# Maxima over a head's thirteen key tiles as a tree of elementwise maxima, in an eight-core cross-attention and state-space block

## The chip, the cores and the metric

One Trainium2 chip, 8 cores. Every core runs the same program on one of the eight batch elements; no core talks to another. The metric is the device time in microseconds of the slowest core.

## What is computed

A block of three parts on x of shape (8, 64, 512), in this order: cross-attention to a context of 1601 rows, a state-space mixer, and a routed low-rank layer. The change lies in the first:

```
q = rmsnorm(layernorm(x) @ Wq.T)          # 32 heads of 128
k = rmsnorm(ctx @ Wk.T);  v = ctx @ Wv.T  # 8 key/value heads of 128, each shared by 4 query heads
scores = einsum('bhqd,bhkd->bhqk', q, k) / sqrt(128) + attention_mask
attn   = softmax(scores, axis=-1)         # over the 1601 keys
x = x + einsum('bhqk,bhkd->bhqd', attn, v) reshaped @ Wo.T
```

The softmax needs a value to subtract from the scores of a row before the exponential. The reference takes the row's maximum over the keys.

## The kernel before

**Tiling.** Attention goes through the 8 key/value heads (`U = 8`, called heads below, s = 0 to 7). A head has 256 query columns (4 query heads x 64 rows, `QC`) and 13 key tiles of 128 (`KT`; the last has 65 real keys). Scores lie with the keys on the partitions: `S` is `[128, 2, 13, 256]` in f32 in SBUF, with two slots for two heads. Products of projections and scores are made of three f16 matmuls (high x high, high x low, low x high), so that most tensors exist as a high part, which ScalarE writes, and a low part, which VectorE or GpSimd subtracts.

**A head, by the names of the code.** TensorE's `scores(s, p)` fills PSUM bank `pS` with two key tiles, p = 0 to 6 (p = 6 has one). VectorE's `evacuate(s, p)` (L863) scales them, adds the mask and writes them to `S`; each increments `s_out`, seven times a head. VectorE's `maximum(s)` (L872) then takes one `tensor_reduce` over the 13 tiles, read with a stride of 256 elements, into `mx` (128 partitions x 256). TensorE turns `mx` (`turn_maxima`, L495), VectorE reduces it to `top` (`overall`, L887), TensorE spreads it over the partitions (`spread_maxima`, L501), VectorE subtracts it from `S` in two halves (`subtract`, L894), ScalarE takes exponentials (L719) and their f16 part `p_h` (L725), and GpSimd makes `p_l` from two SBUF operands (`low`, L290). TensorE's `values` multiplies both with the values one head later. GpSimd's `total` (L298 to L310) sums the exponentials of the head before by a tree of its own over `S`, from two SBUF operands each, and `low_squares` (L1020) makes the low part of the keys' squares, again from two SBUF operands.

**The next head's queries and keys.** While head s is scored, TensorE also computes keys `K0` to `K3` of head s + 1 (`keys(i)`, 400 columns each) and two-tile pieces of values. VectorE writes their low parts (`fill`, L818 for keys, L823 for values). The queries of head s + 1 go from `query` on TensorE over ScalarE, VectorE (`query_mean`) and GpSimd (`query_power`) to VectorE's `query_normed(s + 1)` (L843), then to TensorE's `turn_query(s + 1)` (L459), which waits for it, then to `query_high` and `query_low` (L848). `wq_split` (L831) and `w_split` (L808) on VectorE split the weights of later heads, from two SBUF operands.

**What sets the order.** Each engine has one queue and runs it strictly in the order in which the code is written; the order of each is written out by hand in a loop over s, and semaphores tie the engines together. Nothing reorders. On TensorE a head ends: scores(4), scores(5), K2, scores(6), K3, `turn_query(s + 1)`, a piece of values, `values(s - 1, 0)`, `turn_maxima(s)`, `values(s - 1, 1)`, `squares(s + 1)`, `spread_maxima(s)`, a piece of values, `turn_squares(s + 1)`. On VectorE it ends: evacuate(5), low part of K1, evacuate(6), `query_normed(s + 1)`, `maximum(s)`, low parts of K2 and K3, `query_low`, `wq_split`, `overall(s)`, weight splits, `subtract(s, 0)`. In the last head (s = 7) the reduction is cut in two: `first_maxima` (L878) over twelve tiles before evacuate(6), and `last_maxima` (L883) with the thirteenth after it. `query_normed` is absent there.

Of the kernel before, what the change touches and what calls it, by code (L numbers as in the profile page):

```python
# [4 lines left out]
F32 = mybir.dt.float32  # L5
F16 = mybir.dt.float16
ALU = mybir.AluOpType
ACT = mybir.ActivationFunctionType
AX = mybir.AxisListType
# [3 lines left out]
P = 128  # L13
# [5 lines left out]
QC = REP * TOK  # L19
KT = -(-KEYS // P)  # L20
# [33 lines left out]
def wait(eng, sem, value):  # L54

    if value > 0:
        eng.wait_ge(sem, value)
# [78 lines left out]
def value_jobs(s):  # L136

    if s % 2 == 0:
        return [(s // 2, f) for f in range(LEAD_VALUES, VFILLS)]
    return [((s + 1) // 2, f) for f in range(LEAD_VALUES)] if s + 1 < KV_HEADS else []  # L140
# [43 lines left out]
def cross_attention(nc, keep, home, mixer, x, ctxT, maskT, wq, wkv, wo, norm_w):  # L184
    with ExitStack() as ctx:
        def sb(name, shape, dt):
            return ctx.enter_context(nc.sbuf_tensor(name, shape, dt))
# [7 lines left out]
        U = KV_HEADS  # L195
# [10 lines left out]
        S = sb("S", [P, 2, KT, QC], F32)  # L206
# [4 lines left out]
        ql = sb("ql", [P, 2, QC], F16)  # L211
        o_all = sb("o_all", [P, KV_HEADS, QC], F32)
        mx = sb("mx", [P, QC], F32)
        top = sb("top", [P, 2], F32)
        psum_p = sb("psum_p", [P, QC], F32)
        psum_hl = sb("psum_hl", [P, 2, QC], F16)
# [574 lines left out]
        def _(dve):  # L791
# [19 lines left out]
            def fill(job):  # L811
                kind, a, i = job
                n = FILL[job]
                bank = pF[n % 3]
                dve.wait_ge(fill_hi, n + 1)
                if kind == "K":
                    c0, w = CH[i]
                    dve.scalar_tensor_tensor(out=k_l[:, a % 2, c0:c0 + w], in0=bank[:, 0:w], scalar=S_KV / (S_CTX * S_W),  # L818
                                             in1=k_h[:, a % 2, c0:c0 + w], op0=ALU.mult, op1=ALU.subtract).then_inc(fill_lo, 1)
                else:  # L820
                    nt = len(value_tiles(i))
                    rows = P if nt == 2 else TAIL
                    dve.scalar_tensor_tensor(out=v_l[0:rows, a % 2, 2 * i:2 * i + nt, :],  # L823
                                             in0=bank[0:rows, 0:nt * 2 * HD].rearrange("p (t c) -> p t c", c=2 * HD),
                                             scalar=S_KV / (S_CTX * S_W), in1=v_h[0:rows, a % 2, 2 * i:2 * i + nt, :],
                                             op0=ALU.mult, op1=ALU.subtract).then_inc(fill_lo, 1)

            def wq_split(s, half):
                dve.wait_ge(wq_hi, s - WHOLE_QUERIES + 1)
                rows = slice(half * KC // 2, (half + 1) * KC // 2)  # L830
                dve.scalar_tensor_tensor(out=wq_parts[:, 1, rows, :], in0=wq_stage[:, rows, :], scalar=S_W, in1=wq_parts[:, 0, rows, :],  # L831
                                         op0=ALU.mult, op1=ALU.subtract).then_inc(wq_lo, 1)

            def query_mean(s):
                wait(dve, qss_ok, s + 1)
                wait(dve, qrs_ok, s)
                scale = 1.0 if s < WHOLE_QUERIES else S_CTX * S_W
                dve.tensor_scalar(q_ms[:, :], q_ss[:, :], 1.0 / (HD * S_Q * S_Q), EPS * scale ** 2 / (S_Q * S_Q), ALU.mult, ALU.add).then_inc(qms_ok, 1)

            def query_normed(s):  # L840
                wait(dve, qrs_ok, s + 1)
                wait(dve, qt_ok, s)
                dve.tensor_tensor(qs[:, :, :], pq.rearrange("p (j c) -> p j c", j=2),  # L843
                                  q_rs[:, :].unsqueeze(2).to_broadcast([P, 2, HD]), ALU.mult).then_inc(qs_ok, 1)
# [6 lines left out]
            def norms(s):  # L851
                wait(dve, zt_ok, s + 1)
                dve.tensor_scalar(z[:, s % 2, :].rearrange("p (j c) -> p c j", c=4), pQ[:, P:2 * P].rearrange("p (c x) -> p c x", c=4)[:, :, 0:4],  # L853
                                  (S_KV * S_Q) ** 2 * HD * EPS, None, ALU.add).then_inc(z_ok, 1)

            def evacuate(s, p):
                if p == 0:
                    wait(dve, rk_ok, s + 1)
                    wait(dve, sum_ok, 5 * (s - 1))
                wait(dve, s_ok, 7 * s + p + 1)  # L860
                bank = pS[(s * 7 + p) % 2]
                for t in range(2 * p, min(2 * p + 2, KT)):
                    ins = dve.scalar_tensor_tensor(  # L863
                        out=S[:, s % 2, t, :].rearrange("p (r q) -> p r q", r=REP),
                        in0=bank[:, t % 2, :].rearrange("p (r q) -> p r q", r=REP),
                        scalar=rk[:, s % 2, t:t + 1], in1=mask[:, t, :].unsqueeze(1).to_broadcast([P, REP, TOK]),
                        op0=ALU.mult, op1=ALU.add)
                ins.then_inc(s_out, 1)

            def maximum(s):  # L870
                wait(dve, s_out, 7 * (s + 1))
                dve.tensor_reduce(mx[:, :], S[:, s % 2, :, :].rearrange("p t q -> p q t"), AX.X, ALU.max).then_inc(mx_ok, 1)  # L872

            def first_maxima(s):

                dve.wait_ge(mt_ok, s)
                dve.wait_ge(s_out, 7 * s + 6)
                dve.tensor_reduce(mx[:, :], S[:, s % 2, 0:KT - 1, :].rearrange("p t q -> p q t"), AX.X, ALU.max).then_inc(folded, 1)  # L878

            def last_maxima(s):  # L880
                dve.wait_ge(folded, 1)
                dve.wait_ge(s_out, 7 * U)
                dve.tensor_tensor(mx[:, :], mx[:, :], S[:, s % 2, KT - 1, :], ALU.max).then_inc(mx_ok, 1)  # L883

            def overall(s):
                wait(dve, mt_ok, s + 1)
# [2 lines left out]
            def subtract(s, h):  # L889
                if h == 0:  # L890
                    wait(dve, mb_ok, s + 1)
                t0, t1 = parts(s)[h]
                v = S[:, s % 2, t0:t1, :]
                dve.tensor_tensor(v, v, pO[s % 2][:, 1, :].unsqueeze(1).to_broadcast([P, t1 - t0, QC]), ALU.subtract).then_inc(sub_ok, 1)  # L894

            def output(s):
                wait(dve, den_ok, s + 1)
                bank = pO[s % 2]
                dve.reciprocal(o_all[:, s, :], den_bank(s)).then_inc(o_ok, 1)
                dve.wait_ge(o_ok, 2 * s + 1)  # L900
                dve.wait_ge(pv_ok, s + 1)
                dve.scalar_tensor_tensor(out=o_all[:, s, :], in0=bank[:, 0, :], scalar=1.0 / S_KV, in1=o_all[:, s, :],
                                         op0=ALU.mult, op1=ALU.mult).then_inc(o_ok, 1)
# [47 lines left out]
            for s in range(U):  # L951
                ahead = s + 1 < U

                def keys(i):
                    if ahead:
                        fill(("K", s + 1, i))

                if s:
                    norms(s)
                    for job in value_jobs(s - 1)[:2]:  # L960
                        fill(("V",) + job)
                    subtract(s - 1, 1)
                evacuate(s, 0)
                evacuate(s, 1)
                if s:
                    for job in value_jobs(s - 1)[2:]:
                        fill(("V",) + job)
                evacuate(s, 2)
                if ahead:
                    query_mean(s + 1)  # L970
                evacuate(s, 3)
                if s == 0:
                    wq_split(s + 2, 0)
                if s > 1:
                    output(s - 2)
                evacuate(s, 4)
                keys(0)
                evacuate(s, 5)
                keys(1)
                if not ahead:  # L980
                    first_maxima(s)
                evacuate(s, 6)
                if not s:
                    keys(2)
                if ahead:
                    query_normed(s + 1)
                    maximum(s)
                else:
                    last_maxima(s)
                if s:  # L990
                    keys(2)
                keys(3)
                if ahead:
                    query_low(s + 1)
                if s + 2 < U:
                    wq_split(s + 2, 1 if s == 0 else 0)
                overall(s)
                if s % 2 == 0 and s + 2 < U:
                    w_split(s + 3)
                    w_split(s + 4)  # L1000
                if 0 < s < U - 2:
                    wq_split(s + 2, 1)
                subtract(s, 0)
# [780 lines left out]
```

## Time and profile before

| | us |
|---|---|
| median of 3 runs | 398.94 (398.47 to 399.53) |
| span of the profiled execution, slowest core (core 5) | 389.7 |
| spans of the eight cores in it | 377.1 to 389.7 |
| TensorE busy on that core | 362.6 (93%) |
| VectorE busy | 301.0 (77%) |
| GpSimd busy | 212.2 (54%) |
| ScalarE busy | 182.1 (47%) |
| attention | about 0 to 272 |
| mixer and routed layer | from 272 to the end |

The span goes from the first to the last instruction of a core; the median is 9.2 us above it, which is what lies around the span. Durations of single instructions are those of this one execution. The engines are named PE (TensorE), PEld (its weight loads), DVE (VectorE), ACT (ScalarE), POOL (GpSimd) and SP in the rows.
### The profile page before, as it was taken

How to read it: one execution, taken by the hardware profiler on the slowest of the kernel's cores; microseconds unless marked ns; L12 is line 12 of the kernel's file. 1: busy time of each engine (PE TensorE's matmuls, PEld its weight loads, DVE VectorE, ACT ScalarE, POOL GpSimd, SP SyncE). 2: the span in 40 equal slices, each digit the busy share in tenths (PEclk: the TensorE clock that was granted, in tenths of full speed). 3: DMA queues.
4: the chain of work that ended last, by engine and by line, in shares of the span. 5: the costliest groups of instructions: out<-in, count | busy, mean ns of one | idle time of the engine just before them, and what ended most of it. 6: DMA issues, size and time to landing. Idle time of an engine off the chain costs nothing. (4 is left out here: it accounts for less than half of the span.)

```text
span 389.7 us, 7565 instructions; the slowest of 8 cores (377.1 to 389.7 us)
## 1 busy us (share of the span) xinstructions
PE 362.6 (93%) x2951; PEld 248.6 (64%) x2951; DVE 301.0 (77%) x560; ACT 182.1 (47%) x332; POOL 212.2 (54%) x201
## 2 busy tenths in 40 slices
PE   5989988989989989989998999999996999999996
PEld 4555676678677678677687688465753344444574
DVE  3772898797999798899799796985557677777852
ACT  3663834917915825934833734324055633333210
POOL 0115415599797797798698696601105444444520
PEclk9899999999999999999999999999998788888888
DMA  7968007003007003004103700999999999960000
GB/s 177 295 184 278 2 2 217 0 2 109 0 3 217 0 3 109 1 2 155 62 2 108 209 8 11 294 318 341 336 336 338 333 341 338 330 233 1 2 0 15
DMA packets 12672, 55.62 MB, mean 143 GB/s; under 512 B 2782, under 2 KB 6302, under 8 KB 9566
## 3 DMA queue, kind: packets, MB, share of 16 engines
q1 hardware_dynamic: 12638, 55.15, 44.2%
q8 instruction: 24, 0.39, 0.4%
q14 instruction: 10, 0.08, 0.1%
HBM read 55.01 MB, written 0.13 MB: 142 GB/s over the span
## 5 line engine op out<-in xcount | busy, mean ns | idle before, releaser
L290 POOL TENSOR_TENSOR p_l<-S,p_h 128x1792 f16<-128x1792 f32 (+2 forms) x15 | 48.6, 3241 | 30.5 <-ACT p_h L725 30.5
L863 DVE SCALAR_TENSOR_TENSOR S<-pS,rk,mask 128x256 f32<-128x256 f32 x104 | 44.7, 475 | 21.2 <-PE pS L402 17.0
L402 PE MATMUL pF<-w_h,context 128*128 128x256 f16 (+1 forms) x288 | 50.4, 273 | 3.7 <-DVE values L823 3.7
L1020 POOL TENSOR_TENSOR keys<-keys 128x400 f16<-128x400 f32 (+1 forms) x32 | 31.3, 980 | 27.9 <-ACT keys L681 27.9
L872 DVE TENSOR_REDUCE mx<-S 128x256 f32<-128x3328 f32 x7 | 41.8, 5975 | 0.0
L402 PE MATMUL pS<-qh,keys 128*128 128x256 f16 x208 | 40.7, 273 | 1.1 <-DVE S L863 1.0
L402 PE MATMUL pF<-context,w_h 128*128 128x400 f16 (+1 forms) x160 | 40.2, 333 | 0.9 <-DVE xT L119 0.9
L402 PE MATMUL pF<-w_l,context 128*128 128x256 f16 (+1 forms) x144 | 39.3, 273 | 0.0
L719 ACT ACTIVATE S<-S,lnb 128x1792 f32<-128x1792 f32 (+3 forms) x18 | 27.5, 1532 | 23.8 <-DVE S L894 23.8
L402 PE MATMUL pO<-p_h,values 128*128 128x256 f16 x208 | 36.9, 273 | 0.0
L402 PEld LDWEIGHTS pF<-w_h,context 128*128 128x128 f16 (+1 forms) x288 | 28.6, 99 | 7.8 <-DVE values L823 4.7
L894 DVE TENSOR_TENSOR S<-S,pO 128x1792 f32<-128x1792 f32 (+3 forms) x18 | 30.1, 1684 | 2.8 <-PE pO L501 2.8
L402 PE MATMUL pO<-p_l,values 128*128 128x256 f16 x104 | 28.3, 273 | 0.0
L402 PE MATMUL pS<-ql,keys 128*128 128x256 f16 x104 | 28.3, 272 | 0.0
L402 PE MATMUL acc<-context,w_h 128*128 128x400 f16 (+1 forms) x96 | 25.2, 345 | 2.9 <-DVE context L796 2.9
L1025 POOL TENSOR_TENSOR rk<-z,half 128x13 f32<-128x13 f32 x8 | 19.6, 2450 | 13.5 <-DVE z L853 13.5
L402 PE MATMUL pF<-context,w_l 128*128 128x400 f16 (+1 forms) x80 | 26.5, 331 | 0.0
L1581 DVE SCALAR_TENSOR_TENSOR m_cv<-m_tr,prm,m_cv 128x63 f32<-128x63 f32 (+2 forms) x96 | 25.0, 320 | 1.8 <-DVE m_cv L1573 0.5
L725 ACT ACTIVATE p_h<-S 128x1792 f16<-128x1792 f32 (+3 forms) x18 | 25.7, 1435 | 0.1
L831 DVE SCALAR_TENSOR_TENSOR wq_st<-wq_st 128x1024 f16<-128x1024 f32 x12 | 24.6, 2051 | 0.0
L402 PEld LDWEIGHTS pS<-qh,keys 128*128 128x128 f16 x208 | 20.3, 97 | 6.6 <-DVE S L863 2.3
L402 PEld LDWEIGHTS pO<-p_h,values 128*128 128x128 f16 x208 | 20.3, 98 | 3.9 <-issue 1.6
(286 smaller groups left out, 843.2 us busy)
## 6 DMA issues: line engine op xcount, KB each, us to landing
wq_st<-wq_dram SPq DMA_DIRECT2D x8, 1024.0 KB, 7.0
context<-win_dram SPq DMA_DIRECT2D x2, 2560.0 KB, 19.6
keys<-win_dram SPq DMA_DIRECT2D x2, 2560.0 KB, 26.6
values<-win_dram SPq DMA_DIRECT2D x2, 2560.0 KB, 20.3
m_win<-win_dram SPq DMA_DIRECT2D x2, 2560.0 KB, 22.8
wq_st<-wo_dram SPq DMA_DIRECT2D x8, 512.0 KB, 11.4
w_st<-wkv_dram SPq DMA_DIRECT2D x7, 512.0 KB, 5.0
w_st<-wo_dram SPq DMA_DIRECT2D x4, 512.0 KB, 11.1
```

What stands on the lines that cost most here:

```text
L290: eng.tensor_tensor(p_l[:, s % 2, t0:t1, :], S[:, s % 2, t0:t1, :], p_h[:, s % 2, t0:t1, :], ALU.subtract).then_inc(done, 1)
L402: mm = pe.matmul(out, u, v, start=first and j == 0, stop=final and j == 2)
L719: act.activation(S[:, s % 2, t0:t1, :], S[:, s % 2, t0:t1, :], ACT.Exp, bias=lnb[:, 0:1]).then_inc(exp_ok, 1)
L725: act.activation(p_h[:, s % 2, t0:t1, :], S[:, s % 2, t0:t1, :], ACT.Copy).then_inc(ph_ok, 1)
L831: dve.scalar_tensor_tensor(out=wq_parts[:, 1, rows, :], in0=wq_stage[:, rows, :], scalar=S_W, in1=wq_parts[:, 0, rows, :], op0=ALU.mult, o ...
L863: ins = dve.scalar_tensor_tensor(out=S[:, s % 2, t, :].rearrange("p (r q) -> p r q", r=REP), in0=bank[:, t % 2, :].rearrange("p (r q) -> p ...
L872: dve.tensor_reduce(mx[:, :], S[:, s % 2, :, :].rearrange("p t q -> p q t"), AX.X, ALU.max).then_inc(mx_ok, 1)
L894: dve.tensor_tensor(v, v, pO[s % 2][:, 1, :].unsqueeze(1).to_broadcast([P, t1 - t0, QC]), ALU.subtract).then_inc(sub_ok, 1)
L1020: pool.tensor_tensor(sq_l[:, c0:c0 + w], sq_f[:, c0:c0 + w], sq_h[:, c0:c0 + w], ALU.subtract).then_inc(sql_ok, 1)
L1025: pool.tensor_tensor(rk[:, s % 2, 0:KT], z[:, s % 2, 0:KT], half[:, 0:KT], ALU.pow).then_inc(rk_ok, 1)
L1581: i = dve.scalar_tensor_tensor(out=cv[:, g % 2, j, m:], in0=tr[:, g % 2, j, 0:TOK - m], scalar=tap, in1=cv[:, g % 2, j, m:], op0=ALU.mult, ...
```

## The change

The maximum over the tiles is taken by elementwise maxima of two operands into a new tile `mxt` (`[128, 6, 256]`, f32), in place of one `tensor_reduce` over all of `S`. For every head, the last one too: `fold_twelve` takes tiles 0 to 5 against tiles 6 to 11 (1536 elements a partition), `fold_six` the first three results against the other three (768), `fold_tail` result 0 against result 1 and, after evacuate(6), result 2 against the thirteenth tile (256 each), and `maximum` the two that are left (256). `fold_twelve` is written right after evacuate(5), `fold_six` after the low part of K1, `fold_tail` after evacuate(6) and ahead of `query_normed`. The maxima are the same numbers as before.

```diff
+        mxt = sb("mxt", [P, 6, QC], F32)
...
+            def fold_twelve(s):
+                dve.wait_ge(s_out, 7 * s + 6)
+                T = S[:, s % 2, :, :]
+                dve.tensor_tensor(mxt[:, :, :], T[:, 0:6, :], T[:, 6:12, :], ALU.max).then_inc(folded, 1)
+
+            def fold_six(s):
+                dve.wait_ge(folded, 4 * s + 1)
+                dve.tensor_tensor(mxt[:, 0:3, :], mxt[:, 0:3, :], mxt[:, 3:6, :], ALU.max).then_inc(folded, 1)
+
+            def fold_tail(s):
+                dve.wait_ge(folded, 4 * s + 2)
+                dve.tensor_tensor(mxt[:, 0, :], mxt[:, 0, :], mxt[:, 1, :], ALU.max).then_inc(folded, 1)
+                dve.wait_ge(s_out, 7 * (s + 1))
+                dve.tensor_tensor(mxt[:, 2, :], mxt[:, 2, :], S[:, s % 2, KT - 1, :], ALU.max).then_inc(folded, 1)
+
             def maximum(s):
-                wait(dve, s_out, 7 * (s + 1))
-                dve.tensor_reduce(mx[:, :], S[:, s % 2, :, :].rearrange("p t q -> p q t"), AX.X, ALU.max).then_inc(mx_ok, 1)
...
+                wait(dve, mt_ok, s)
+                dve.wait_ge(folded, 4 * (s + 1))
+                dve.tensor_tensor(mx[:, :], mxt[:, 0, :], mxt[:, 2, :], ALU.max).then_inc(mx_ok, 1)
...
                 keys(0)
                 evacuate(s, 5)
+                fold_twelve(s)
                 keys(1)
-                if not ahead:
-                    first_maxima(s)
+                fold_six(s)
                 evacuate(s, 6)
                 if not s:
                     keys(2)
+                fold_tail(s)
                 if ahead:
                     query_normed(s + 1)
-                    maximum(s)
-                else:
-                    last_maxima(s)
+                maximum(s)
```

On the queues of TensorE, ScalarE, GpSimd and SP nothing moves. VectorE's queue in the middle of attention, from the second half of evacuate(4) and evacuate(5) of head 3 (`pS` are the score banks, `qs` the normed queries of head 4, `ql` their low part, `keys` the low parts of K1, K2 and K3 of head 4). Before:

```order
L863 SCALAR_TENSOR_TENSOR S<-pS0,rk,mask 128x256 x2
L818 SCALAR_TENSOR_TENSOR keys<-pF1,keys 128x400
L863 SCALAR_TENSOR_TENSOR S<-pS1,rk,mask 128x256
L843 TENSOR_TENSOR qs<-pQ,q_rs 128x256
L872 TENSOR_REDUCE mx<-S 128x256
L818 SCALAR_TENSOR_TENSOR keys<-pF2,keys 128x400
L818 SCALAR_TENSOR_TENSOR keys<-acc,keys 128x401
L848 SCALAR_TENSOR_TENSOR ql<-pQ,nwp,qh 128x256
L831 SCALAR_TENSOR_TENSOR wq_st<-wq_st 128x1024
L887 TENSOR_REDUCE top<-pO1 128x2
```

The same place after, with the line numbers of the changed kernel:

```order
L864 SCALAR_TENSOR_TENSOR S<-pS0,rk,mask 128x256 x2
L874 TENSOR_TENSOR mxt<-S 128x1536
L819 SCALAR_TENSOR_TENSOR keys<-pF1,keys 128x400
L878 TENSOR_TENSOR mxt<-mxt 128x768
L864 SCALAR_TENSOR_TENSOR S<-pS1,rk,mask 128x256
L882 TENSOR_TENSOR mxt<-mxt 128x256
L884 TENSOR_TENSOR mxt<-mxt,S 128x256
L844 TENSOR_TENSOR qs<-pQ,q_rs 128x256
L889 TENSOR_TENSOR mx<-mxt 128x256
L819 SCALAR_TENSOR_TENSOR keys<-pF2,keys 128x400
L819 SCALAR_TENSOR_TENSOR keys<-acc,keys 128x401
L849 SCALAR_TENSOR_TENSOR ql<-pQ,nwp,qh 128x256
```

Four of the five new instructions now stand ahead of the write of `qs`, where before the single reduction stood behind it. In the last head VectorE's queue reads, from evacuate(5) on, before:

```order
L863 SCALAR_TENSOR_TENSOR S<-pS0,rk,mask 128x256 x2
L878 TENSOR_REDUCE mx<-S 128x256
L863 SCALAR_TENSOR_TENSOR S<-pS1,rk,mask 128x256
L883 TENSOR_TENSOR mx<-mx,S 128x256
L887 TENSOR_REDUCE top<-pO1 128x2
```

and after:

```order
L864 SCALAR_TENSOR_TENSOR S<-pS0,rk,mask 128x256 x2
L874 TENSOR_TENSOR mxt<-S 128x1536
L878 TENSOR_TENSOR mxt<-mxt 128x768
L864 SCALAR_TENSOR_TENSOR S<-pS1,rk,mask 128x256
L882 TENSOR_TENSOR mxt<-mxt 128x256
L884 TENSOR_TENSOR mxt<-mxt,S 128x256
L889 TENSOR_TENSOR mx<-mxt 128x256
L893 TENSOR_REDUCE top<-pO1 128x2
```

There the twelve tiles of the old first reduction are folded by two instructions, and three small ones stand where one stood.

## Rows read from the trace of the kernel before

**Rows 1.** The profile's page: the span, and busy time of each engine.

```profile
span 389.7 us, 7565 instructions; the slowest of 8 cores (377.1 to 389.7 us)
PE 362.6 (93%) x2951; PEld 248.6 (64%) x2951; DVE 301.0 (77%) x560; ACT 182.1 (47%) x332; POOL 212.2 (54%) x201
```

**Rows 2.** Waits of PE, 30 to 270 us: us in total, times, longest us.

```profile
PE pO L501 <- DVE top L887: 6.8, 6, 1.3
PE pF L402 <- DVE values L823: 2.7, 3, 1.1
...
PE pO L495 <- DVE mx L883: 0.8, 1, 0.8
```

**Rows 3.** DVE's instructions by shape, 30 to 270 us: busy us, mean ns, idle before.

```profile
L872 DVE TENSOR_REDUCE mx<-S 128x256 f32<-128x3328 f32 x7 | 41.8, 5975 | 0.0
L831 DVE SCALAR_TENSOR_TENSOR wq_st<-wq_st 128x1024 f16<-128x1024 f32 x12 | 24.6, 2051 | 0.0
...
L290 DVE TENSOR_TENSOR p_l<-S,p_h 128x1024 f16<-128x1024 f32 x1 | 1.2, 1224 | 0.4 <-ACT p_h L725 0.4
...
L883 DVE TENSOR_TENSOR mx<-mx,S 128x256 f32<-128x256 f32 x1 | 0.4, 425 | 0.1
```

**Rows 4.** DVE in order of time: head 1, then head 3 (start us, us, instruction).

```profile
72.90 0.86 DVE L863 SCALAR_TENSOR_TENSOR S<-pS,rk,mask 128x256 f32<-128x256 f32 x2
...
133.63 0.86 DVE L863 SCALAR_TENSOR_TENSOR S<-pS,rk,mask 128x256 f32<-128x256 f32 x2
134.41 0.56 DVE L818 SCALAR_TENSOR_TENSOR keys<-pF,keys 128x400 f16<-128x400 f32 x1
134.95 0.48 DVE L863 SCALAR_TENSOR_TENSOR S<-pS,rk,mask 128x256 f32<-128x256 f32 x1
135.36 0.41 DVE L843 TENSOR_TENSOR qs<-pQ,q_rs 128x256 f32<-128x256 f32 x1
135.69 5.99 DVE L872 TENSOR_REDUCE mx<-S 128x256 f32<-128x3328 f32 x1
...
142.94 2.76 DVE L831 SCALAR_TENSOR_TENSOR wq_st<-wq_st 128x1024 f16<-128x1024 f32 x1
```

**Rows 5.** POOL in order of time: head 1, then head 3.

```profile
75.86 3.11 POOL L290 TENSOR_TENSOR p_l<-S,p_h 128x1536 f16<-128x1536 f32 x1 [0.42 <-ACT p_h L725]
...
134.03 3.11 POOL L290 TENSOR_TENSOR p_l<-S,p_h 128x1536 f16<-128x1536 f32 x1 [0.42 <-ACT p_h L725]
137.09 0.95 POOL L1020 TENSOR_TENSOR keys<-keys 128x400 f16<-128x400 f32 x1
138.37 0.95 POOL L1020 TENSOR_TENSOR keys<-keys 128x401 f16<-128x401 f32 x1 [0.33 <-ACT keys L681]
139.28 3.46 POOL L298 TENSOR_TENSOR S<-S 128x1536 f32<-128x1536 f32 x1
142.81 1.82 POOL L300 TENSOR_TENSOR S<-S 128x768 f32<-128x768 f32 x1
144.71 1.59 POOL L302 TENSOR_TENSOR S<-S 128x256 f32<-128x256 f32 x1
...
148.04 0.73 POOL L306 TENSOR_TENSOR psum_hl<-S 128x256 f16<-128x256 f32 x1
```

**Rows 6.** PE in order of time: the turn of the next queries, heads 1 and 3.

```profile
76.48 0.38 PE L459 MATMUL pQ<-ident,qs 128*128 128x128 f32 x2
...
136.79 0.38 PE L459 MATMUL pQ<-ident,qs 128*128 128x128 f32 x2
```

**Rows 7.** Stretches: PE busy (instructions), granted clock, DMA share, GB/s.

```profile
4.90:8.30 3.40, 0.97 (x9) 1.00 0.83 192
8.30:11.70 3.40, 2.92 (x9) 0.50 1.00 290
...
298.40:301.80 3.40, 2.33 (x13) 0.51 0.98 326
301.80:305.20 3.40, 3.40 (x18) 0.50 1.11 371
```

More of the change, by code:

```diff
@@ L868, in evacuate @@
                 ins.then_inc(s_out, 1)
-            def maximum(s):
-                wait(dve, s_out, 7 * (s + 1))
-                dve.tensor_reduce(mx[:, :], S[:, s % 2, :, :].rearrange("p t q -> p q t"), AX.X, ALU.max).then_inc(mx_ok, 1)
[L874 to L883, printed above, removed]
+            def fold_twelve(s):
[10 more added lines that the diff above has]
+                dve.tensor_tensor(mxt[:, 2, :], mxt[:, 2, :], S[:, s % 2, KT - 1, :], ALU.max).then_inc(folded, 1)
+            def maximum(s):
+                wait(dve, mt_ok, s)
+                dve.wait_ge(folded, 4 * (s + 1))
+                dve.tensor_tensor(mx[:, :], mxt[:, 0, :], mxt[:, 2, :], ALU.max).then_inc(mx_ok, 1)
             def overall(s):
```

## The prediction, made before the changed kernel ran

> **What bounds the kernel now.** I read the busy shares first, then TensorE's waits, then the order of time around one reduction. TensorE is busy 93% of the span and VectorE 77% [rows 1], so a shorter reduction pays only where TensorE waits for it. Between 30 and 270 us the waits that this could touch are 6.8 us for `top`, 2.7 us for low parts of values that stand behind late VectorE work, and 0.8 us for `mx` in the last head: 10.3 us in all [rows 2]. That is the most that a faster maximum can return. The third thing to see is slack on the other side. In head 3 the turn of the next queries starts at 136.79 [rows 6], and VectorE had finished them at 135.36 + 0.41 = 135.77 [rows 4]. TensorE is 1.0 us late there; whatever is written ahead of `query_normed` has that much room and no more, because TensorE's queue does not reorder.
>
> **What the change removes.** Seven reductions of 5975 ns [rows 3] and one in two parts in the last head.
>
> **What it adds, alone.** Elementwise operations with two SBUF operands cost 425 ns for 256 elements and 1224 ns for 1024 [rows 3], so about 1.04 ns an element more: 0.96 us for 768 and 1.76 us for 1536, the recorded duration. The next instruction starts about 0.1 us before such a duration ends (133.63 + 0.86 against 134.41 [rows 4]), so on the queue they take 1.66, 0.86 and three times 0.33: 3.5 us in place of 5.9.
>
> **The move.** Ahead of `query_normed` now stand 1.66 + 0.86 + 2 x 0.33 = 3.2 us. Evacuate(5) of head 3 ends at 134.45. Low part of K1 0.5, evacuate(6) 0.4, the folds 3.2 and `query_normed` 0.4 give 138.95: with nothing else in the way, `turn_query` waits 2.2 us from 136.79. Nothing hides it: the next instructions of TensorE are behind it, and later ScalarE's and VectorE's work hangs on TensorE's. A DMA isn't moved.
>
> **The shared access.** The rows show that a VectorE instruction with two SBUF operands and a GpSimd instruction never run together. `wq_split` has 1024 elements, which take 1.22 us [rows 3]. The one at 142.94 took 2.76 and ended at 145.70, which is 1.2 us after GpSimd's L300 ended (142.81 + 1.82 = 144.63) [rows 4, 5]. GpSimd's L302, due at 144.71, then took 1.59 where the same size took 0.73 at 148.04 [rows 5]: it waited for VectorE in turn. So whoever comes second waits for the whole instruction of the first, and when both wait they alternate. The reduction has one SBUF operand, and it kept to 5.99 us beside four GpSimd instructions [rows 4, 5]. Every fold has two.
>
> The Trainium skill, SBUF — State Buffer, section "SBUF: two separate sides", states this as an exclusive lock that is held for the full instruction and that a VectorE operation with two SBUF inputs needs too. The trace agrees. The skill's VectorE: DVE Perf Modes, section "Rules for kernel authors", speaks for the change instead: expect one element a cycle from `tensor_reduce` on a hot path, and restructure. The trace differs on the first half, 5.98 us for 3328 elements being 1.8 ns each; by the rule alone the sum would be that of the rival without the lock below.
>
> **Head 3 step by step with the alternation,** durations from rows 4 and 5:
> - `fold_twelve` is due at 134.45. GpSimd's `low` has held the access since 134.03, until 137.1 [rows 5]. It runs 137.1 to 138.8.
> - GpSimd's K2 squares have waited: 138.8 to 139.7. VectorE writes K1's low part until 139.3, then waits; `fold_six` 139.7 to 140.6.
> - GpSimd's K3 squares: 140.6 to 141.5. Evacuate(6) until 141.0; first instruction of `fold_tail` 141.5 to 141.85.
> - GpSimd's L298, 3.45 us long, has come due: 141.85 to 145.3. The second instruction of `fold_tail` ends at 145.65.
> - `query_normed` has one SBUF operand and ends at 146.0. TensorE's `turn_query` waits from 136.79 to 146.0: **9.2 us**.
>
> `maximum` then waits for L300 until 147.4 and is done at 147.8, but TensorE needs `mx` only 5.1 us after `turn_query`, so it and `top` are on time.
>
> **The other heads.** In heads 2 to 6 evacuate(5) ends and `low` starts in the same relation (`low` 0.4 us earlier each time), and after a stall both hang on TensorE's K1 and scores again, so the relation returns: five heads at 9.2 = 46 us. In head 1 evacuate(5) ends at 73.7, ahead of `low` at 75.86 [rows 4, 5]: `fold_twelve` goes through, `fold_six` lets K1's squares pass, `low` takes 77.2 to 80.3, the tail ends at 81.9 with K2's squares between, `query_normed` at 82.3: 5.8 us after 76.48 [rows 6]. In head 0 GpSimd has only squares of 0.95 us; I take the 2.2 us of the bare move and one more of these, with a bit for K2's low part that stands ahead: 3.4 us. Sum of the stalls 55 us.
>
> **What returns.** The 10.3 us of rows 2: after the stall VectorE is ahead of TensorE and nothing waits for `top`. In the last head GpSimd is idle at that point, the folds run bare, and `mx` is early.
>
> **The clock.** TensorE now stands still for up to 9 us. In the trace of before, a stretch with 0.97 us of work in 3.4 at 4.9 us was followed by a granted clock of 0.50 until 11.7, and from 298.4 to 305.2 it was 0.5 again [rows 7]: the lower level (1.2 GHz), for 3.4 and for 6.8 us. Matmul work in such a stretch loses half of it, 1.7 to 3.4 us. Seven stalls: 12 to 24 us, or nothing if the level recovers while TensorE is idle. I take 12, since a part of each low stretch should fall into the stall.
>
> **Sum.** 389.7 + 55 - 10 + 12 = 446.7 us of span. The median lies 9.2 us above this execution's span, so **456 us**.
>
> **The rivals.**
> - *Shorter turns at the access.* VectorE keeps it between `fold_tail`'s two instructions, or wins it from `low` (0.4 us decide). Without L298 in between, `query_normed` ends near 142.3, a stall of 5.6; six of these and 3.4 are 37, less 10, plus 0 to 12 of clock: 426 to 438. For it: 0.4 us is little. Against: in rows 4 and 5 neither engine ever passes twice while the other waits.
> - *No exclusion for these folds* (the lock only touches conversions, say). Stall 2.2 in each of seven heads, 15 us, less 10.3: 404, with the clock untouched. Against: GpSimd's own additions and `wq_split` show it in every head.
> - *Faster.* VectorE's queue, 2.4 us shorter a head, sets the period, and the folds return the full 10.3 us while `query_normed` lands in time: 389. It decides if `query_normed` ends less than 1.5 us after TensorE's need (10.3 over seven heads). The bare folds already land 2.2 us late, so two-operand maxima would have to run at twice the rate of rows 3, with no lock.
> - *Worse.* `fold_tail` comes after L298 has taken its turn and meets L300 too, 1.8 us more in five heads, and the clock costs its upper price: 389.7 + 64 - 10 + 24 + 9 = 477.
>
> **Chances.** Forecast 0.55 (440 to 468), shorter turns 0.25, no exclusion 0.10, faster 0.04, worse 0.06. The range reaches from the low end of the shorter turns to just over the forecast's own: 424 to 472. Faster by over 0.3% 0.04, within 0.3% (what a measurement of this kernel can tell) 0.02, slower 0.94.
>
> **What the profile after would show.** Right: `fold_twelve` recorded at about 4.4 us in heads 2 to 6, starting beside a `low`; the second instruction of `fold_tail` at 3.8; TensorE waiting for `qs` (L844) some 9 us a head; no wait for `top`; granted clock of 0.5 behind each stall. If `fold_twelve` shows 1.76 us in every head, the exclusion is wrong; if it is long but the waits for `qs` are near 5.6, the turns are. A stall in which the clock stays 1.0 takes off the 12 us. Heads further apart than 38 to 40 us would mean a wait that I did not see, GpSimd's delayed `total` first, though its results have 4 us to spare before the next `rk`.

## The result and the profile after

The changed kernel takes **456.12 us** (median of 4 runs, 454.85 to 456.55) against 399.11 us for the kernel before (4 runs, 398.47 to 399.53): a ratio of **1.144** (95% interval 1.1405 to 1.147), 57 us slower. The forecast was 456, in a range of 424 to 472.

The profile of the changed kernel is that of its slowest core, 6. Its span and busy shares, against [rows 1]:

```profile
span 452.9 us, 7601 instructions; the slowest of 8 cores (445.8 to 452.9 us)
PE 387.2 (85%) x2951; PEld 261.1 (58%) x2951; DVE 321.6 (71%) x591; ACT 182.2 (40%) x332; POOL 218.7 (48%) x201
```

TensorE's share fell from 93% to 85% for the same 2951 matmuls, and its busy time rose by 25 us. Two things happened to it: it stood still, and it ran slower. Its waits between 30 and 330 us, since attention is longer now, against [rows 2] (us in total, times, longest):

```profile
PE pQ L460 <- DVE qs L844: 49.6, 7, 8.1
PE pF L403 <- DVE values L824: 0.9, 1, 0.9
```

The waits for `top` and for `mx` are gone, that for values is down to one, and in their place stand seven waits for the normed queries. VectorE's new instructions by shape, in the same stretch, against the 5975 ns of the reduction in [rows 3] (busy us, mean ns, idle before):

```profile
L874 DVE TENSOR_TENSOR mxt<-S 128x1536 f32<-128x1536 f32 x8 | 30.5, 3808 | 0.3
L884 DVE TENSOR_TENSOR mxt<-mxt,S 128x256 f32<-128x256 f32 x8 | 22.6, 2828 | 0.0
L832 DVE SCALAR_TENSOR_TENSOR wq_st<-wq_st 128x1024 f16<-128x1024 f32 x12 | 14.6, 1213 | 0.0
...
L889 DVE TENSOR_TENSOR mx<-mxt 128x256 f32<-128x256 f32 x8 | 11.0, 1370 | 0.1
...
L878 DVE TENSOR_TENSOR mxt<-mxt 128x768 f32<-128x768 f32 x8 | 9.7, 1209 | 0.0
...
L882 DVE TENSOR_TENSOR mxt<-mxt 128x256 f32<-128x256 f32 x8 | 6.0, 754 | 0.0
```

Three instructions of the same 256 elements have means of 754, 1370 and 2828 ns: size doesn't set them. `wq_split`, 2051 ns in [rows 3], is back at 1213: in head 3 it starts at 178.51, when the last of GpSimd's four folds of `total` (L304) has just ended at 178.50. Head 3 in order of time, VectorE (start us, us, instruction), against [rows 4]:

```profile
164.54 4.49 DVE L874 TENSOR_TENSOR mxt<-S 128x1536 f32<-128x1536 f32 x1
168.96 0.56 DVE L819 SCALAR_TENSOR_TENSOR keys<-pF,keys 128x400 f16<-128x400 f32 x1
169.44 1.21 DVE L878 TENSOR_TENSOR mxt<-mxt 128x768 f32<-128x768 f32 x1
170.57 0.47 DVE L864 SCALAR_TENSOR_TENSOR S<-pS,rk,mask 128x256 f32<-128x256 f32 x1
170.97 0.76 DVE L882 TENSOR_TENSOR mxt<-mxt 128x256 f32<-128x256 f32 x1
171.66 3.63 DVE L884 TENSOR_TENSOR mxt<-mxt,S 128x256 f32<-128x256 f32 x1
175.21 0.41 DVE L844 TENSOR_TENSOR qs<-pQ,q_rs 128x256 f32<-128x256 f32 x1
175.54 1.69 DVE L889 TENSOR_TENSOR mx<-mxt 128x256 f32<-128x256 f32 x1
```

and GpSimd beside it, against [rows 5]:

```profile
164.32 3.10 POOL L291 TENSOR_TENSOR p_l<-S,p_h 128x1536 f16<-128x1536 f32 x1 [0.42 <-ACT p_h L726]
167.38 4.07 POOL L1025 TENSOR_TENSOR keys<-keys 128x400 f16<-128x400 f32 x2
171.41 3.59 POOL L299 TENSOR_TENSOR S<-S 128x1536 f32<-128x1536 f32 x1
175.09 1.87 POOL L301 TENSOR_TENSOR S<-S 128x768 f32<-128x768 f32 x1
```

`low` came 0.2 us ahead of `fold_twelve` and ended at 167.42; the fold ended at 169.03, 1.6 us later, which is its bare length on the queue. The two squares of 0.95 us together took 4.07, because each waited for a fold. Then L299 got in between the two instructions of `fold_tail`: the second is recorded from 171.66 to 175.29, and L299 ended at 175.00. The step-by-step working of the prediction can be laid over these rows, instruction by instruction. TensorE's turn of the queries in head 1 and in head 3, against [rows 6], and its granted clock (the share of its full speed) in stretches around the turn of head 3, against [rows 7]:

```profile
92.36 0.69 PE L460 MATMUL pQ<-ident,qs 128*128 128x128 f32 x2 [7.23 <-DVE qs L844]
...
175.68 0.69 PE L460 MATMUL pQ<-ident,qs 128*128 128x128 f32 x2 [8.13 <-DVE qs L844]
```

```profile
170.00:173.00 3.00, 0.00 (x0) 0.94 0.00 0
173.00:176.00 3.00, 0.32 (x2) 0.50 0.00 0
176.00:179.00 3.00, 3.00 (x16) 0.50 0.00 0
...
194.00:197.00 3.00, 3.00 (x23) 0.81 0.00 0
```

After the wait the granted clock is 0.50 with TensorE fully busy, and some 15 us later it is 0.81, which no core of the kernel before showed in this part.

For the numbers below: the kernel before takes 381 to 383 us in an undisturbed execution and 390 us or more in one in which the clock of some cores is lowered for a long stretch, so every ratio below compares undisturbed executions on one chip. The profiles of the first eight experiments show no 0.81 on any core. Four of the expected times had been worked out from 399 and 456 us; of those the added time can be compared, and not the time itself.

### The profile page after: what moved, and what is told of

Its sections match the earlier page's. It is cut to its first block and busy times, and to the rows that moved or that the text cites. A ratio compares the mean times of both kernels' runs of the same rounds, so it can differ in the third digit from the quotient of the medians.

```text
span 452.9 us, 7601 instructions; the slowest of 8 cores (445.8 to 452.9 us)
## 1 busy us (share of the span) xinstructions
PE 387.2 (85%) x2951; PEld 261.1 (58%) x2951; DVE 321.6 (71%) x591; ACT 182.2 (40%) x332; POOL 218.7 (48%) x201
## 5 line engine op out<-in xcount | busy, mean ns | idle before, releaser
L403 PE MATMUL pF<-w_h,context 128*128 128x256 f16 (+1 forms) x288 | 67.4, 331 | 0.9 <-DVE values L824 0.9
L1025 POOL TENSOR_TENSOR keys<-keys 128x400 f16<-128x400 f32 (+1 forms) x32 | 44.2, 1387 | 29.4 <-ACT keys L682 29.2
L460 PE MATMUL pQ<-ident,qs 128*128 128x128 f32 x16 | 5.3, 430 | 49.6 <-DVE qs L844 49.6
L403 PE MATMUL pF<-w_l,context 128*128 128x256 f16 (+1 forms) x144 | 47.5, 330 | 0.0
L403 PE MATMUL pS<-qh,keys 128*128 128x256 f16 x208 | 45.5, 294 | 0.9 <-DVE S L864 0.9
L403 PE MATMUL pF<-context,w_h 128*128 128x400 f16 (+1 forms) x160 | 44.5, 363 | 0.0
L403 PEld LDWEIGHTS pF<-w_h,context 128*128 128x128 f16 (+1 forms) x288 | 34.9, 121 | 9.8 <-DVE values L824 1.2
L874 DVE TENSOR_TENSOR mxt<-S 128x1536 f32<-128x1536 f32 x8 | 30.5, 3808 | 0.3
L689 ACT ACTIVATE values<-pF 128x512 f16<-128x512 f32 (+1 forms) x20 | 11.0, 552 | 47.4 <-PE pF L403 47.4
L893 DVE TENSOR_REDUCE top<-pO 128x2 f32<-128x256 f32 x8 | 3.4, 424 | 32.6 <-PE pO L496 32.6
```

The costliest lines, as they stand in the source:

```text
L403: mm = pe.matmul(out, u, v, start=first and j == 0, stop=final and j == 2)
L874: dve.tensor_tensor(mxt[:, :, :], T[:, 0:6, :], T[:, 6:12, :], ALU.max).then_inc(folded, 1)
L1025: pool.tensor_tensor(sq_l[:, c0:c0 + w], sq_f[:, c0:c0 + w], sq_h[:, c0:c0 + w], ALU.subtract).then_inc(sql_ok, 1)
```

## The experiments

**The place, the tree and the clock, each alone.** First the changed kernel with TensorE's wait filled by matmuls whose results nobody reads:

```diff
                 if ahead:
+                    wait(pe, s_out, 7 * s + 6)
+                    keep_clock(pe, pS[(7 * s + 5) % 2][:, 0, :], ident, (12, 24)[s] if s < 2 else 38)
                     turn_query(s + 1)
```

> The changed kernel with 12, 24 and then 38 idle identity matmuls ahead of turn_query in heads 0, 1 and 2 to 6 (about 0.2 us each at the full clock), into a score bank that is free; they fit into the wait for the normed queries. My theory says that the low granted clock behind each wait is a price of TensorE's standing still: the 0.50 stretches go, the folds and the moment at which the queries are normed stay where they are in a head, and the time falls by 10 to 18 us to 438 to 446. The rival, that the clock's fall has no share in the time because TensorE waits anyway, says 455 to 457. A second rival, that the matmuls added draw the clock down to the 0.81 level for longer, says 450 or more with more 0.81 in the rows.

422.23 us, ratio 1.107 (1.103 to 1.112). The time expected, 438 to 446 us, had been worked out from the 456 of the first chip; what can be compared is the fall, against the 10 to 18 us expected, and it is worked out below. TensorE in head 2, on core 7:

```profile
112.00 8.65 PE L64 MATMUL pS<-ident 128*128 128x128 f32 x76
120.63 0.44 PE L460 MATMUL pQ<-ident,qs 128*128 128x128 f32 x2
```

and VectorE's second instruction of `fold_tail` just before:

```profile
116.59 3.65 DVE L886 TENSOR_TENSOR mxt<-mxt,S 128x256 f32<-128x256 f32 x1
```

The folds are as slow as before and the queries as late (in head 2 it is 10.8 us from the start of `fold_twelve` to the end of `query_normed`), but the mean granted clock is 0.98 to 0.99 on every core, where the changed kernel has 0.87 to 0.89, or 0.92 without the 0.81 (below). To price this, the changed kernel was run again:

> The changed kernel unaltered, on one chip with the next three and beside the kernel before. The four runs of the last call came from a chip that never showed the 0.81 clock, where the kernel before takes 382 us and the changed kernel with its stalls filled 422. There the changed kernel should come at 422 plus the price of the low clock, 12 to 16 us: 434 to 438, a ratio of 1.14 to 1.15. If the low clock costs nothing, 422 to 424 (1.105 to 1.11). On a chip with the 0.81 level 454 to 458.

437.91 us, ratio 1.148 (1.145 to 1.152). Subtracting the filled run, **the low clock costs 15.7 us**, give or take 2 by the intervals of the two ratios. (The two runs come from two chips, on which the kernel before takes 382.0 and 381.6 us.) The trace says the same by another way: on core 0 TensorE is busy for 31.3 us at a clock of 0.50 between 40 and 310 us, and half of that is 15.7. Its waits and one turn, on core 0:

```profile
PE pQ L460 <- DVE qs L844: 51.7, 7, 8.4
```

```profile
125.80 0.69 PE L460 MATMUL pQ<-ident,qs 128*128 128x128 f32 x2 [8.43 <-DVE qs L844]
```

The waits are 4.4 us in head 0, 5.2 in head 1 and 8.4 in each of heads 2 to 6.

The place alone, without a new two-operand instruction: the kernel before with its reduction ahead of the next head's queries.

```diff
                 if ahead:
-                    query_normed(s + 1)
                     maximum(s)
+                    query_normed(s + 1)
```

> The kernel before with maximum(s), still one reduction with one SBUF operand, ahead of query_normed(s + 1). No new use of the shared access: this prices the place alone. query_normed ends 5.9 us later, at 141.7 in head 3 against 136.8 when TensorE is there: a wait of 4.9 us in 7 heads, 34 us, less the 9.5 us of waits for top and values that it covers, plus 5 to 20 us of lower clock: 428 to 443. If a wait at turn_query were covered by other work, 399 to 405.

424.36 us, ratio 1.111 (1.109 to 1.114): 42 us more than the kernel before, where 29 to 44 were expected. TensorE's waits:

```profile
PE pQ L459 <- DVE qs L843: 35.9, 7, 7.3
```

They are 7.3 us in head 0 and 4.8 in each of the other six. So one instruction of 5.9 us that GpSimd does not hold up, put ahead of `query_normed`, costs about 42 us in this kernel. The granted clock was 0.93 to 0.95.

**The tree alone.** All five folds where the reduction stood:

```diff
                 evacuate(s, 5)
-                fold_twelve(s)
                 keys(1)
-                fold_six(s)
                 evacuate(s, 6)
...
                 if ahead:
                     query_normed(s + 1)
+                fold_twelve(s)
+                fold_six(s)
+                fold_tail(s)
                 maximum(s)
```

> The same five folds, but in the place of the reduction, behind query_normed; nothing of the next head's work is moved. Theory of the exclusive access: the folds take 3.5 us bare but about 12 us beside GpSimd (low, two squares, L298 and L300 in between), mx is ready 6 us later than with the reduction, and TensorE waits at turn_maxima: 430 to 440. The rival, that the early place of the folds did the harm and the tree itself is the cheaper way: 390 to 397.

415.32 us, ratio 1.088 (1.083 to 1.092): slower than the reduction by 33 us though the place is the same. The expected 430 to 440 us were 31 to 41 more than 399, and 33 fits them. The wait, 31 us in place of 0.8, and the second instruction of `fold_tail` (durations in ns, least, median and most):

```profile
PE pO L496 <- DVE mx L889: 31.0, 6, 6.3
```

```profile
L884 DVE TENSOR_TENSOR mxt<-mxt,S x8: 417/3635/3637, 52.5 to 289.5; 128x256 f32<-128x256 f32 x8
```

That settles the rival "the tree is the cheaper way and only its place did harm": it is the dearer way here, beside GpSimd. Last, the early folds with the queries ahead of them:

```diff
                 evacuate(s, 5)
+                if ahead:
+                    query_normed(s + 1)
                 fold_twelve(s)
...
                 fold_tail(s)
-                if ahead:
-                    query_normed(s + 1)
                 maximum(s)
```

> The changed kernel with query_normed ahead of fold_twelve, all else in its place. If the wait at turn_query comes only from what is written ahead of query_normed, it goes. By the alternation with GpSimd mx is then ready as late as before, about 13 us after evacuate(5), and the wait moves to turn_maxima: 5 to 6 us a head in heads 2 to 6, plus some 1 us for top: 430 to 442. If the exclusion isn't what delays the folds, mx comes 4.5 us after evacuate(5), nothing waits, and the time is 389 to 399.

405.37 us, ratio 1.061 (1.058 to 1.064). TensorE's first waits:

```profile
PE pO L496 <- DVE mx L889: 11.7, 6, 3.5
PE pF L403 <- DVE keys L819: 10.6, 5, 2.1
```

The wait did move behind the turn of the queries, but I had missed half of it: it falls on the low part of K1, which stands behind `fold_twelve`, before it falls on `mx`. Together 22 us, where I expected 5 to 6 us a head in five heads for `mx` alone; the kernel takes 23 us more than the kernel before, less than the 31 to 43 expected. The early tree with the queries first is the best of the trees tried in all heads, and still 6% slower than the reduction.

**The cause of the long folds.** Here GpSimd's work is cut in two steps, in the changed kernel. First its four folds of `total` work on one column of the 256, so the sum of the exponentials is left incomplete:

```diff
-            eng.tensor_tensor(T[:, 0:6, :], T[:, 0:6, :], T[:, 6:12, :], ALU.add).then_inc(sum_ok, 1)
+            eng.tensor_tensor(T[:, 0:6, 0:1], T[:, 0:6, 0:1], T[:, 6:12, 0:1], ALU.add).then_inc(sum_ok, 1)
```

and so for the other three.

> The changed kernel with GpSimd's four folds of total (L298 to L303) cut to one column of the 256, so that L298 no longer holds the shared access for 3.45 us; the sum of exponentials is wrong for that. low and the squares stay. Theory: the second instruction of fold_tail no longer waits (0.4 us recorded in place of 3.63), the wait at turn_query falls by 3.3 us in five heads, and the time by 15 to 20 us against the changed kernel (ratio to the kernel before 1.09 to 1.11). If fold_tail's second instruction is held up by something else, nothing changes.

420.57 us, ratio 1.103 (1.099 to 1.106), 17.3 us less than the changed kernel. TensorE's waits, and VectorE's two instructions of `mxt` in question (durations min/median/max):

```profile
PE pQ L460 <- DVE qs L844: 35.7, 7, 5.2
```

```profile
L874 DVE TENSOR_TENSOR mxt<-S x8: 1757/4206/4216, 47.7 to 291.3; 128x1536 f32<-128x1536 f32 x8
...
L884 DVE TENSOR_TENSOR mxt<-mxt,S x8: 409/418/1155, 52.7 to 294.7; 128x256 f32<-128x256 f32 x8
```

The median of the second instruction of `fold_tail` goes from 3.63 us to 0.42, and the waits fall by 16.0 us, 3.2 in each of five heads. `fold_twelve` is unmoved at 4.2. Second, GpSimd's `low` as well, which now writes zeros in the first two heads and one column of 256 behind them:

```diff
         def low(eng, s, h, done):
...
+            if eng is nc.gpsimd and s < 2:
+                eng.memset(p_l[:, s % 2, t0:t1, :], 0.0).then_inc(done, 1)
+                return
+            w = 1 if eng is nc.gpsimd else QC
-            eng.tensor_tensor(p_l[:, s % 2, t0:t1, :], S[:, s % 2, t0:t1, :], p_h[:, s % 2, t0:t1, :],
+            eng.tensor_tensor(p_l[:, s % 2, t0:t1, 0:w], S[:, s % 2, t0:t1, 0:w], p_h[:, s % 2, t0:t1, 0:w],
```

> As the run without the sum's folds, and GpSimd's low too writes one column of 256 (zeros in the first two heads), so that only the squares of 0.95 us still share the access; parts of the probabilities' low half are left out. Theory: fold_twelve is recorded at 1.76 us in heads 2 to 6, query_normed ends 5.0 to 5.8 us after evacuate(5) and turn_query waits 2.2 to 3.3 us a head, which is the price of the place alone: ratio to the kernel before 1.02 to 1.06. If the folds are slow for another reason than GpSimd, fold_twelve stays at 4.5 and the ratio at 1.14.

406.86 us, ratio 1.067 (1.063 to 1.071). The same views:

```profile
PE pQ L464 <- DVE qs L848: 23.0, 7, 4.4
```

```profile
L878 DVE TENSOR_TENSOR mxt<-S x8: 1757/1758/1759, 47.5 to 279.0; 128x1536 f32<-128x1536 f32 x8
```

```profile
L888 DVE TENSOR_TENSOR mxt<-mxt,S x8: 412/1158/1161, 52.5 to 282.4; 128x256 f32<-128x256 f32 x8
```

`fold_twelve` is 1.76 us in all eight heads. The second instruction of `fold_tail` is at 1.16 in most of them, for GpSimd's squares of 0.95 us are still there and now fall beside it. The waits are 3.3 us a head, of which the prediction gave 2.2 to the bare move and up to 1 to the squares that are still there. The ratio came out just over the expected range: the standstills were short, but the clock still fell behind them (0.95 to 0.96 on the cores). The control, the kernel before with both cuts:

> The control: the kernel before with the same cuts in GpSimd's low and total. wq_split is no longer held up (1.22 us in place of 2.76), so the waits for top go: 5 to 8 us less than the kernel before, a ratio of 0.98 to 0.985. The difference to the run without pairs is what early folds cost without GpSimd in the way: 13 to 30 us.

Only one of its four executions can be compared, the profiled one at 373.35 us, so there is no interval; it is 8.3 us under the 381.64 of the kernel before, just over the 5 to 8 expected. The changed kernel with both cuts takes 33 us more than this one, above the 13 to 30 expected: 23 us of it are waits for the queries, and the clock is 0.95 to 0.96 there against 0.99 here. The waits for `top` are down to one of 0.8 us:

```profile
PE pO L505 <- DVE top L891: 0.8, 1, 0.8
```

**Can the finding be used?** The waits for `top` in [rows 2] are the same contention: `overall` stands behind a `wq_split` that GpSimd holds up, and without GpSimd's long instructions they went. Four kernels tried to take them out, each with the reduction kept in heads 0 to 6. The first moves one line:

```diff
+                overall(s)
                 if s + 2 < U:
                     wq_split(s + 2, 1 if s == 0 else 0)
-                overall(s)
```

> The kernel before, reduction and all, with one line moved: VectorE's overall(s), which TensorE waits for, ahead of wq_split(s + 2), which is held up by GpSimd's L298. Theory: the six waits for top (6.8 us) are the same exclusive access seen from the other side, since wq_split stands there for 2.4 to 2.8 us in place of 1.2; with overall ahead of it they go: ratio to the kernel before 0.980 to 0.988. If TensorE then waits for something else in the same place, 0.995 to 1.0.

The second adds the tree in the last head alone (`last_maxima` and `first_maxima` with the five folds in place of the reduction there):

> The same, and the tree of maxima in the last head only, where GpSimd has nothing queued and no next queries are normed. Theory: the folds run bare (1.76 us for the first), mx is ready 2 us earlier, and the wait of 0.8 us for it goes: 0.5 to 1.0 us less than the run with overall first alone, which rounds may not tell apart (0.2%). If GpSimd's low of head 6 still holds the first fold up, no difference or slower.

The third and the fourth also move `w_split`:

```diff
                     for job in value_jobs(s - 1)[:2]:
                         fill(("V",) + job)
+                    if s % 2 and s + 1 < U:
+                        w_split(s + 2)
+                        w_split(s + 3)
                     subtract(s - 1, 1)
```

> The run before, and in heads 0, 2 and 4 VectorE's two w_split moved behind the low parts of values of the next head, so that subtract and these low parts no longer wait behind them. Theory: the waits of TensorE for values (2.7 us) go too: 1.5 to 2.7 us less. Rival: evacuate(0) of the next head is then 2.4 us later and TensorE waits for a score bank there: 0 to 3 us more.

> As the run with the splits late (overall first, tree in the last head only), but only the values' w_split moves behind the low parts of values; the keys' one stays ahead of subtract. With both moved the two waits of about 2 us for low parts of values went and two of up to 2.8 us for low parts of keys came. Theory: half of each, so about 2 us less waiting than either: 0.3 to 1.0% below the kernel before where the clock is undisturbed, a ratio of 0.985 to 0.997. If the two kinds of wait only trade places, 0.997 to 1.003.

None gave a verdict. The kernel before itself ranged from 381.5 to 411.6 us beside them, and they from 378.5 to 426.8: medians of 409.73, 403.87, 381.05 and 385.03 us, against 401.10, 401.10, 401.10 and 400.63. The lowest single executions were 379.70 (third) and 378.53 us (fourth), against 381.52 and 381.70 of the kernel before beside them. One more comparison can be made on record, of single cores in place of the slowest one: the spans of all cores with a granted clock above 0.97 average 378.6 us in the kernel before and 377.1, 375.4, 376.0 and 375.4 in the four, from 18 to 50 spans each. That speaks for a gain of 0.4 to 0.9%, less than the 1.2 to 2% that was expected of the first alone, and the time of the slowest core has not shown it. The profile does show what happened to the waits. With `overall` first, on core 6, where the granted clock was 0.98, those for `top` are gone and those for values have grown from 2.7 us:

```profile
PE pF L402 <- DVE values L823: 6.0, 3, 2.2
```

so about half of the 6.8 us was lost again at once. With both kinds of `w_split` late, waits of 2.2 to 4.8 us for low parts of keys (by core) came in place of those for values, and with only the values' `w_split` late both were smaller, 1.3 us for values and up to 2.3 for keys. In the last head the tree did what its price says, since GpSimd's last `low` ends as the first fold begins and nothing is queued behind it:

```profile
243.65 6.67 POOL L291 TENSOR_TENSOR p_l<-S,p_h 128x1792 f16<-128x1792 f32 x2 [3.83 <-ACT p_h L726]
```

```profile
250.26 1.76 DVE L878 TENSOR_TENSOR mxt<-S 128x1536 f32<-128x1536 f32 x1
...
254.18 0.42 DVE L889 TENSOR_TENSOR mx<-mxt 128x256 f32<-128x256 f32 x1
```

`mx` is ready 4.3 us after the first fold began. In the kernel before, reduction, evacuation and last maximum took 6.4:

```profile
250.77 5.49 DVE L878 TENSOR_REDUCE mx<-S 128x256 f32<-128x3072 f32 x1
...
256.75 0.42 DVE L883 TENSOR_TENSOR mx<-mx,S 128x256 f32<-128x256 f32 x1
```

TensorE no longer waits for `mx` there.

## Why the prediction was right, and where it was not

**The shared access, one whole instruction at a time and in turns.** Shown. Taking away GpSimd's long sums brought the second instruction of `fold_tail` from 3.63 us to its bare 0.42, and taking away `low` brought `fold_twelve` from 4.21 to 1.76; moving the folds or filling TensorE's wait did neither. The recorded 4.4 us for `fold_twelve` (4.49 and 4.21 on two chips) and 3.8 for the second of `fold_tail` (3.63) were as forecast. The Trainium skill states this as an exclusive lock (SBUF — State Buffer, section "SBUF: two separate sides"), and these runs agree. It adds that a VectorE instruction with two SBUF inputs is held up only by a GpSimd instruction that reads SBUF. The run without pairs shows that case, on core 4, where the instruction of GpSimd only writes:

```profile
111.03 1.38 POOL L292 MEMSET p_l<- 128x1536 f16 x1 [0.40 <-ACT p_h L730]
```

```profile
111.56 1.76 DVE L878 TENSOR_TENSOR mxt<-S 128x1536 f32<-128x1536 f32 x1
```

The two overlap for 0.85 us and the fold keeps its 1.76.

**The wait at `turn_query`.** Right in place, a little large. Forecast 3.4, 5.8 and five times 9.2, 55 us; measured 4.4, 5.2 and five times 8.4, 51.7 us, on the chip without the 0.81. `query_normed` ended 10.8 us after `fold_twelve` came due, not 11.55 (`fold_twelve` was recorded at 4.21 us there, since `low` had started further ahead of it, and the hand-offs behind it were each a bit shorter). In the run that the forecast was for, the waits were 3.4 us in head 0, 7.2 in head 1 and 7.3 to 8.1 in the others, 49.6 us in all. Head 1 was misread: its `fold_twelve` met `low` there (4.49 us) as in the later heads, and did not go through. In the others TensorE came to the turn later, slowed by its clock. The sign that was named, heads more than 38 to 40 us apart, did appear (133.15 to 175.68 is 42.5 us) without an unseen wait behind it: the clock made them longer, and without the 0.81 heads 2 to 6 were 38.9 to 39.6 us apart.

**What returns.** Right: of 10.3 us, all but about 1 went.

**The clock.** Right in kind; the size was 15.7 us, not 12. On core 0 of the run without the 0.81, the low stretch was 10.2 us long in each of the five heads with waits of 8.4 us, longer than the 3.4 and 6.8 that [rows 7] gave. It began inside the wait and about half of it fell on busy time. The rival "it recovers while TensorE is idle" is refuted by the filled run.

**The step that missed: what lies around the span.** The prediction added 9.2 us, as the difference between the median of before and its profiled execution. The changed kernel's profiled execution took 454.85 us with a span of 452.9: only 2 us lie around it. So it is with every execution whose cores' spans are on record: 1.7 to 2.1 us. The 9.2 were mostly something else: the profile and the timed runs of before must have come from executions that differ in their clock. By its own working, 389.7 + 55 - 10 + 12 and 2, the forecast would have been 449 us; what was missing is that the first chip's runs of before and after both carry more of the 0.81 level than that profile. The two errors cancelled, and so did a wait taken too large and a clock taken too small. That the sum met 456.12 to 0.1 us is luck; the mechanism and a slowdown of this size are not. In ratios nothing of this matters: measured without the 0.81, 51.7 of waits less about 9 and plus 15.7 make 58, against 437.9 - 381.6 = 56.

**The chances.** The rival of shorter turns needed VectorE to pass twice; in heads 2 to 6 it never did. "No exclusion" is refuted by the folds' durations, and with "faster" by the tree in the reduction's place. "Worse" did not occur: in heads 2 to 6 the first instruction of `fold_tail` came ahead of GpSimd's sums, and only one of them came ahead of the second.

**In the experiments' expectations** the place alone and the first cut in GpSimd's work were priced well. The second cut and its control came out just beyond what was expected of each, and their difference by more. The run with the queries first was wrong in its path: the low part of K1 behind `fold_twelve` had been left out of the list of what waits behind a slow fold.

## What to carry to other kernels

Before a reduction is replaced by elementwise operations, count their SBUF operands: with two in SBUF, a VectorE instruction here took turns with GpSimd's instructions that also read two, and a short one then cost the length of the long one beside it (0.42 us became 3.63). Price it by the partner's longest row, not by its own; where GpSimd had nothing queued, as in the last head here, the tree was ready 2 us sooner than the reduction. And whatever is put ahead of an instruction that TensorE waits for in its fixed order is paid twice once it is longer than the slack, as a standstill and as a lower clock behind it.

## What the runs showed of the hardware

Filling seven standstills of up to 8.4 us with matmuls that nobody reads gave back 15.7 us of 438, without the folds getting shorter or the queries ready sooner behind them: what changed was the granted clock, from 0.92 to 0.99. On one chip the changed kernel also drew stretches at 0.81 on all eight cores, 117 to 136 us a core in all, and on another none in its profile. Whether the standstills call that level up is open; the first such stretch begins at 18 to 20 us on every core, ahead of the first standstill at about 50 us, so they are not its only cause. The reduction of 3328 strided elements stayed between 5.74 and 6.02 us in the runs that kept it, whatever GpSimd did beside it. That is 1.8 ns for each element read; the bare `fold_twelve` takes 1.14 ns for each of its 1536 results (1757 ns), and reads two elements for each. The slow-looking instruction was the one that nothing here held up.
